# Four layers of attention and expert layers on one core: five kinds of work issued at another step or in another bank

## The chip, the cores and the metric

The kernel runs on one core of one Trainium2 chip. The metric is the time of one execution on the device in microseconds (us); the number given is the median of three runs. One further execution was taken by the hardware profiler.

## The reference

Eight sequences of 100 tokens, 128 wide, pass through four layers. Each layer is a cross attention to a context of 1444 rows (16 heads), then an expert layer, both added to x. Cut to what matters:

```python
x = x + _L0_xattn_ref(_layernorm(x), ctx_1024, mask_BxS2_bk0, ...)   # heads of 8, RMS norm of q and k, masked keys
x = x + _L0_ffn_ref(_layernorm(x), ...)      # 8 experts of 256, grouped top 2 of 8, silu(gate) * up
x = x + _L1_xattn_ref(_layernorm(x), ctx_1024, ...)                  # heads of 64
x = x + _L1_ffn_ref(_layernorm(x), ...)      # switch attention: 8 heads x 5 experts of 64, top 3
x = x + _L2_xattn_ref(_layernorm(x), ctx_1024, ctx_1024, ...)        # heads of 8
x = x + _L2_ffn_ref(_layernorm(x), ...)      # 16 experts of 64, top 4
x = x + _L3_xattn_ref(_layernorm(x), ctx_1024, ctx_1024, mask, ...)  # heads of 8, a mask over all scores
x = x + _L3_ffn_ref(_layernorm(x), ...)      # 8 experts of 192, top 2, capacity 512
```

An expert layer here is dense: every expert's hidden values are computed for all tokens ("up" products, then "down" products) and weighted by the router's result.

## The kernel before, in words

**Slots and steps.** The work of layer l on sequence b is one of 32 slots, s = 8 l + b. A slot has 48 steps: four groups of four heads, times twelve pieces of 128 context rows. In step j every engine runs the same loop body: TensorE computes the scores of its piece (line 1079, in layer 1 line 1072) into bank 0 or 1, ScalarE their exponential (line 1390; in layer 1 VectorE subtracts the maximum first, line 1946, and ScalarE follows with line 1378), TensorE the products with the values (line 1100 for four pieces at once at steps 2, 6 and 10 of a group, line 1125 in layer 1) into bank 4. Sixteen steps ahead (AHEAD) TensorE computes the same scores in another layout (line 1025, in layer 1 line 1023; "max product" below), and VectorE takes their maximum (line 1921, in layer 3 line 1917). The max products turn over banks 2, 3 and 5 (two banks in layer 1), so the max product of step j waits for the maximum of step j - 3.

**Side work.** Everything else is written as generators, one for each kind of work and engine, that yield the step at which the next piece is due, counted from the slot's start (a fraction is run in the next whole step). Weave.run (line 254) is called once per step and runs what is due, lane after lane: the attention's output and norm of the slot before (ffn), its experts, the last part of layer 1's expert layer (switch_out), then for coming slots the queries (prepare), keys and values. On TensorE side work stands at the end of a step, after the max product; on VectorE it stands ahead of the step's maximum. So the slot s carries the side work of p = s - 1 (ffn, experts) and of t = s + 1 (queries, values).

**Banks 6 and 7.** All side products go through these two PSUM banks. unit(bank, ...) (line 723) takes the bank's next turn: it waits until the turn before in the same bank has been read (the reader counts it up with emptied). The order of the turns is the order of TensorE's program, and a step whose turn comes too early makes TensorE, and with it all that stands behind, wait.

**What the change touches.** value_banks (line 102) gives the banks of the four value batches of three pieces, at steps 13, 16, 18 and 20 (TensorE line 767; ScalarE reads each one step later, line 1275). UPS (line 157) gives step and bank of each "up" product pair of the layer: TensorE at the step (line 887), ScalarE's tanh one step later (line 1346), VectorE's two products three and three and a half steps later (lines 1794 and 1797; the second is the one that reads the bank for the last time). DOWNS (line 160) gives the same for "down" units: TensorE at the step (lines 914 and 899), VectorE two steps later (line 1807 for layers 0 and 3, four additions for a unit of layer 0; line 1785 for layer 2, after four scalings, line 1775, at 37.8 to 39.5). pieces (line 164) merges the two lists of one engine by sorting (step, name, number), with these offsets. ffn on TensorE (line 820) holds layer 1's output projection at step 8 (line 828, eight products of two passes), which waits for oT, written by VectorE after the maximum of step 8 (wide_out, line 1954); and for the other layers the transposition of the norm at step 21 (norm_T, line 774, bank 7) and the router's product at 25. ffn on VectorE (line 1670) adds the projection to x, takes mean and variance (norm, line 1488: three instructions; POOL raises to the power -0.5, then VectorE normalizes) and copies the transposed norm (line 1712). The experts on TensorE wait for that copy at step 23 (line 878).

The lines that say it:

```python
UPS = {0: ((24, 6), (27, 7), (29, 6), (32, 7), (34, 6), (37, 7), (42, 7), (44, 6)),
DOWNS = {0: ((39, 6), (50, 7)), 2: ((41, 6),), 3: ((43, 6), (43, 7), (46, 6), (46, 7))}
    return sorted([(at + up, "up", i) for i, (at, _) in enumerate(UPS[l])] +
                  [(at + down, "down", k) for k, (at, _) in enumerate(DOWNS[l])])
```

Of the kernel before, what the change touches and what calls it, by code (L numbers as in the profile page):

```python
# [14 lines left out]
B = 8  # L15
# [42 lines left out]
def layer(s):  # L58
    return s // B


def elem(s):
    return s % B
# [36 lines left out]


def value_banks(t):
    return (6, 7, 6, 7) if t in (0, 2 * B, 2 * B + 1) else (6, 7, 7, 7)


def context_in(t):
# [43 lines left out]
def last_values(s):  # L150
# [3 lines left out]

UPS = {0: ((24, 6), (27, 7), (29, 6), (32, 7), (34, 6), (37, 7), (42, 7), (44, 6)),
       2: ((24, 6), (27, 7), (30, 6), (33, 7)),
       3: ((24, 6), (27, 7), (29, 6), (32, 7), (37, 6), (37, 7))}
DOWNS = {0: ((39, 6), (50, 7)), 2: ((41, 6),), 3: ((43, 6), (43, 7), (46, 6), (46, 7))}  # L160
HM = 6


def pieces(l, up, down):

    return sorted([(at + up, "up", i) for i, (at, _) in enumerate(UPS[l])] +
                  [(at + down, "down", k) for k, (at, _) in enumerate(DOWNS[l])])

# [23 lines left out]
class Marks:  # L192
# [16 lines left out]
    def did(self, name, *key, by=1):  # L209
        self.count[name] = self.count.get(name, 0) + by  # L210
        self.mark[(name,) + key] = self.count[name]
        return self.sem(name), by

    def seen(self, name, *key):
        return self.sem(name), self.known[0][(name,) + key] if self.known else 1
# [11 lines left out]
    def filled(self, *key):  # L227
        return self.sem(f"fill{self.unit[key][0]}"), 1

    def full(self, *key):  # L230
        bank, n = self.known[1][key] if self.known else (6, 1)
        return self.sem(f"fill{bank}"), n

    def emptied(self, *key):
        bank, n = self.known[1][key] if self.known else (6, 1)
        return self.sem(f"read{bank}"), 1

    def empty(self, *key):
        bank, n = self.known[1][key] if self.known else (6, 1)
        return self.sem(f"read{bank}"), n  # L240
# [26 lines left out]
def build(nc, a, known):  # L267
    with ExitStack() as ctx:
# [151 lines left out]
        def unit_ps(*key):  # L420
            return bank[st.bank_of(*key)]
# [290 lines left out]
        def _(pe):  # L712
            def busy(n):

                for _ in range(n):
                    pe.matmul(bank[1][:, 384:512], ones[:, :], ones[:, :], start=True, stop=True, skip_group_check=True)
# [6 lines left out]
            def unit(at, *key):  # L723

                n = st.take(at, *key)
                if n:
                    pe.wait_ge(st.sem(f"read{at}"), n)
                return bank[at]
# [42 lines left out]
            def norm_T(n, s, at):  # L771
                ps = unit(at, "xnT", n, s)
                pe.wait_ge(*seen(f"xn_{n}", s))
                pe.transpose(ps[:, 0:T], xn[n][:, :], ident[0:T, 0:T]).then_inc(*filled("xnT", n, s))
# [45 lines left out]
            def ffn(p):  # L820

                l = layer(p)
                if l == 1:
                    yield 8
                    ps = unit(7, "y", p)
                    pe.wait_ge(*seen("oT", p, GROUPS - 1))
                    for n in range(8):
                        mm = pe.matmul(ps[0:T, 0:D], oT[:, n * T:(n + 1) * T], w["wo", 1][:, n * 128:(n + 1) * 128],
                                       start=(n == 0), stop=(n == 7))
                    mm.then_inc(*filled("y", p))  # L830
                    yield 13
                    norm_T("F", p, 6)
                    yield from switch(p)
                    return
                yield 11
                if p == SLOTS - 1:
                    busy(4)
                ps = unit(7, "attnT", p)
                pe.wait_ge(*seen("attn", p))
                pe.transpose(ps[:, 0:T], attn[:, :], ident[0:T, 0:T]).then_inc(*filled("attnT", p))  # L840
                yield 14 if l == 0 else 13
                ps = unit(7, "y", p)
                pe.wait_ge(*empty("attnT", p))
                pe.matmul(ps[0:T, 0:D], attnT[:, :], w["wo", l][:, :], start=True, stop=True).then_inc(*filled("y", p))
                yield 21
                if p == SLOTS - 1:
                    busy(14)
                norm_T("F", p, 7)
                yield 25
                ps = unit(7, "logits", p)  # L850
                pe.wait_ge(*empty("xnT", "F", p))
                pe.matmul(ps[0:T, 0:MOE[l][0]], xnT["F"][:, :], w["gw", l][:, :], start=True, stop=True
                          ).then_inc(*filled("logits", p))
                if l == 3:
                    yield 35
                    ps = unit(6, "position", p)
                    pe.wait_ge(*seen("kept", p))
                    pe.matmul(ps[0:T, 0:8], before[0:T, 0:T], msk[:, 0:8], start=True, stop=False)
                    pe.matmul(ps[0:T, 0:8], ones[0:T, 0:T], acnt[:, :], start=False, stop=True).then_inc(*filled("position", p))
# [13 lines left out]
            def experts(p):  # L873
# [5 lines left out]
                for at, what, i in pieces(l, 0, 0):  # L879
                    if what == "up" or l != 2:  # L880
                        yield at
                    if what == "up":
                        ps = unit(UPS[l][i][1], "up", p, i)
                        for n, wn in ((0, "wa"), (1, "wb")):
# [5 lines left out]
                    elif l == 3 and i % 2 == 0:  # L890

                        ps = [unit(DOWNS[l][i + s][1], "down", p, i + s) for s in (0, 1)]
                        pe.wait_ge(*seen("hidden", p, downs[i][0]))
# [11 lines left out]
                    elif l != 3:  # L905
# [3 lines left out]
                        last, outs = downs[i]  # L909
                        ps = unit(DOWNS[l][i][1], "down", p, i)  # L910
                        pe.wait_ge(*(seen("scaled", p, last) if l == 2 else seen("hidden", p, last)))
# [238 lines left out]
            for ch in range(NCH):  # L1150
                mm = pe.matmul(ps[32 * ch:32 * ch + 32, 0:128], headsum[:, 0:128:4], ident[:, :], start=True, stop=True,
                               skip_group_check=True)
            mm.then_inc(*filled("expand"))
            side = Weave(lane((STEPS * (p + 1), ffn(p)) for p in range(SLOTS)),
                         lane((STEPS * (p + 1), experts(p)) for p in range(SLOTS) if layer(p) != 1),
                         lane((STEPS * (p + 1), switch_out(p)) for p in range(B, 2 * B)),
# [42 lines left out]
        def _(act):  # L1199
# [136 lines left out]
            def experts(p):  # L1336
                l = layer(p)
                for at, what, i in pieces(l, 1, 1):
                    if what == "up":
# [4 lines left out]
                        elif p and layer(p - 1) != 1:  # L1344
                            act.wait_ge(*full("down", p - 1, len(DOWNS[layer(p - 1)]) - 1))
                        act.activation(hm[:, i % HM, :], unit_ps("up", p, i)[:, 0:2 * T], ACT.Tanh, scale=0.5
# [118 lines left out]
        def _(dve):  # L1465
# [17 lines left out]
            def link(ins, order):  # L1483

                ins.then_inc(*did(order))
                return so_far(order)

            def norm(n, s, X, order, at, copy):
                m = link(V_.bn_stats(bn[n][:, :], X), order)
                yield at + 0.4  # L1490
                dve.wait_ge(*m)
                m = link(V_.bn_aggr(mv[n][:, :], bn[n][:, :]), order)
                yield at + 0.8
                dve.wait_ge(*m)
                V_.tensor_scalar(rstd[n][:, :], mv[n][:, 1:2], 1e-5, None, ALU.add).then_inc(*did(f"ln_var_{n}", s))  # L1495
                yield at + 2.4
                dve.wait_ge(*seen(f"ln_rstd_{n}", s))
                V_.tensor_scalar(xn[n][:, :], X, mv[n][:, 0:1], rstd[n][:, 0:1], ALU.subtract, ALU.mult
                                 ).then_inc(*did(f"xn_{n}", s))
                yield copy  # L1500
                dve.wait_ge(*full("xnT", n, s))
# [168 lines left out]
            def ffn(p):  # L1670
                l = layer(p)
                X = x[:, elem(p), :]
                F = "order_F"
                if l == 1:
                    yield 9
                    dve.wait_ge(*full("y", p))
                    V_.tensor_tensor(X, X, unit_ps("y", p)[0:T, 0:D], ALU.add).then_inc(*emptied("y", p))
                    yield 9.5
                    dve.wait_ge(*empty("y", p))
                    yield from norm("F", p, X, F, 9.5, 14)  # L1680
                    if p > B:
                        dve.wait_ge(*full("sw", p - 1, 3 * SE - 1))
                    V_.tensor_copy(xnT["F"][:, :], unit_ps("xnT", "F", p)[:, 0:T]).then_inc(*emptied("xnT", "F", p))
                    yield from switch(p)
                    return
# [12 lines left out]
                at = 15 if l == 0 else 14  # L1698
# [5 lines left out]
                m = link(V_.tensor_tensor(X, X, yb[:, :], ALU.add), F)  # L1704
                yield at + 1
                dve.wait_ge(*m)
                yield from norm("F", p, X, F, at + 1, 22)
                if p and layer(p - 1) != 1:
                    dve.wait_ge(*full("up", p - 1, MOE[layer(p - 1)][2] - 1))
                elif p:  # L1710
# [29 lines left out]
                at = 35.4 if l == 0 else 32.4  # L1740
# [349 lines left out]
```

## Time and profile before

| | |
|---|---|
| median of 3 runs | 2388.98 us (2387.08 to 2390.13) |
| the profiled execution | 2378.71 us, its span 2376.9 us |
| mean granted TensorE clock | 0.992 |
| TensorE busy | 2235.5 us, 94% |
| VectorE busy | 1785.3 us, 75% |
| ScalarE busy | 1227.5 us, 52% |
| POOL busy | 778.3 us, 33% |

PE is TensorE's matmuls, PEld its weight loads, DVE is VectorE, ACT ScalarE, POOL GpSimd. Times in a timeline count from the span's first instruction. The span is from the first to the last instruction; the execution's own time is 1.8 us more. "Idle before" is the time in which an engine did nothing before an instruction, and the arrow names what ended it. A product's end is modelled, so neighbouring products overlap in the rows.

### The profile page before, as it was taken

Reading aid. Unit: us, or ns where it says so; the run is one execution under the profiler, and the core shown is the slowest. Engines: PE = TensorE matmul, PEld = TensorE weight load, DVE = VectorE, ACT = ScalarE, POOL = GpSimd, SP = SyncE. Lnnn points to the kernel's source line nnn. Section 1 sums busy time; section 2 is a strip of 40 time slices with the busy share of each in tenths; the row PEclk is TensorE's granted clock in tenths of the full one; section 3 lists DMA queues with packets and bytes.
Section 4 is the critical chain, followed back from the end, with each engine's and each line's share of the span. In section 5 each row is a group of like instructions: output and inputs, shape, how many; then the busy total and the mean of one; then the engine's idle time right before and its main releaser. Section 6 shows DMA issues by size and latency. Waiting matters only on the chain.

```text
span 2376.9 us, 47948 instructions
## 1 busy us (share of the span) xinstructions
PE 2235.5 (94%) x17156; PEld 1390.7 (59%) x17156; DVE 1785.3 (75%) x4329; ACT 1227.5 (52%) x2725; POOL 778.3 (33%) x785
## 2 busy tenths in 40 slices
PE   7999999999999999999999898899999999999998
PEld 5565655665655555555555454565666666666666
DVE  5777777786777777777777677877778877777774
ACT  3766666554433333333333345666666666666553
POOL 3211111005556666565757574111111111111000
PEclk8999999999999999999999999999999999999999
DMA  5532222200001011010211133233223333332210
GB/s 136 173 102 71 62 71 56 68 24 36 27 23 49 23 49 45 27 45 27 71 36 36 35 80 128 71 111 78 73 77 94 84 83 80 82 81 79 63 31 3
DMA packets 56279, 154.12 MB, mean 65 GB/s; under 512 B 12732, under 2 KB 18948, under 8 KB 53484
## 3 DMA queue, kind: packets, MB, share of 16 engines
q1 hardware_dynamic: 56044, 151.06, 22.1%
q8 instruction: 138, 2.26, 0.4%
q14 instruction: 97, 0.79, 0.1%
HBM read 123.76 MB, written 27.06 MB: 63 GB/s over the span
## 4 chain that ended last, share of the span: by engine, by line
PE 72%; DVE 14%; ACT 6%; issue 6%; POOL 1%; DMA 0%; DVEq 0%; SPq 0%; ACTq 0%; POOLq 0%
PE bank L1072 10%; PE bank L1125 10%; PE bank L1100 7%; PE bank L1025 6%; PE bank L1079 6%; DVE mxp L1921 5%; PE bank L948 4%; PE bank L887 4%; PE bank L1023 3%; PE bank L767 3%; PE bank L1077 3%; PE bank L738 2%; PE bank L914 2%; PE bank L1113 2%; ACT P L1390 1%
## 5 line engine op out<-in xcount | busy, mean ns | idle before, releaser
L1921 DVE TENSOR_REDUCE mxp<-bank 100x1 f32<-100x482 f32 x1152 | 744.5, 654 | 252.1 <-PE bank L1025 148.1
L1390 ACT ACTIVATE P<-bank 128x400 f32<-128x400 f32 x1224 | 598.7, 505 | 555.0 <-PE bank L1079 505.4
L697 POOL TENSOR_TENSOR accP<-accP,P 128x400 f32<-128x400 f32 x352 | 366.6, 1041 | 315.1 <-ACT P L1378 278.4
L1025 PE MATMUL bank<-KS,qreg 97*128 97x482 bf16 x1152 | 425.4, 369 | 21.8 <-DVE mxp L1921 15.9
L1378 ACT ACTIVATE P<-P 128x400 f32<-128x400 f32 x312 | 167.3, 536 | 513.5 <-DVE P L1946 500.7
L1079 PE MATMUL bank<-qreg,KS 128*128 128x200 bf16 x2304 | 390.9, 251 | 9.5 <-ACT qreg L1407 6.2
L1917 DVE CUSTOM_DVE_ANT_0 early<-bank,early 100x482 f32<-100x482 f32 x384 | 246.7, 656 | 93.6 <-PE bank L1025 87.3
L1125 PE MATMUL bank<-P,vreg 128*128 128x400 f32 x768 | 313.0, 503 | 0.6 <-issue 0.2
L1079 PEld LDWEIGHTS bank<-qreg,KS 128*128 128x128 bf16 x2304 | 208.6, 100 | 166.2 <-ACT P L1390 46.8
L1100 PE MATMUL bank<-P,vreg 128*32 128x300 f32 (+1 forms) x4608 | 258.2, 341 | 1.1 <-ACT P L1390 0.6
L1946 DVE TENSOR_TENSOR P<-bank,shifts 128x400 f32<-128x400 f32 x288 | 164.7, 572 | 123.8 <-PE bank L1072 121.6
L599 POOL TENSOR_TENSOR rstd_S<-rstd_S,half_power 100x1 f32<-100x1 f32 x32 | 17.6, 550 | 644.0 <-DVE rstd_S L1495 644.0
L1100 PEld LDWEIGHTS bank<-P,vreg 128*32 128x32 f32 x4608 | 124.7, 109 | 142.3 <-issue 57.0
L1125 PEld LDWEIGHTS bank<-P,vreg 128*128 128x128 f32 x768 | 141.2, 190 | 101.0 <-issue 10.9
L1072 PE MATMUL bank<-kreg,ctxT 128*128 128x400 f32 x384 | 163.4, 507 | 0.3
L1072 PE MATMUL bank<-qt_odd,ctxT 128*128 128x400 f32 x384 | 163.1, 506 | 0.3
L1025 PEld LDWEIGHTS bank<-KS,qreg 97*128 97x128 bf16 x1152 | 117.2, 102 | 46.1 <-DVE mxp L1921 24.3
L948 PE MATMUL bank<-switch_w,xnT_F 128*100 128x512 f32 x240 | 123.7, 597 | 12.9 <-ACT vreg L1275 7.8
L608 POOL TENSOR_TENSOR kreg<-kreg,kpreg 128x482 f32<-128x482 f32 x66 | 74.5, 1129 | 172.2 <-ACT kpreg L1262 89.1
L1077 PE MATMUL bank<-lifts,early 100*128 100x400 bf16 x384 | 128.9, 336 | 0.5 <-ACT P L1390 0.5
L667 POOL TENSOR_TENSOR early<-early 100x512 f32<-100x512 f32 x96 | 121.8, 1269 | 17.3 <-DVEq L1852 17.1
L613 POOL TENSOR_TENSOR kpreg<-kreg,kpreg 128x482 bf16<-128x482 f32 x66 | 71.0, 1079 | 72.7 <-ACT kpreg L1267 72.5
(257 smaller groups left out, 3413.9 us busy)
## 6 DMA issues: line engine op xcount, KB each, us to landing
KS<-scratch_k SPq DMA_DIRECT2D x288, 90.4 KB
KS<-scratch_odd SPq DMA_DIRECT2D x288, 90.4 KB
ctxT<-in_ctxT SPq DMA_DIRECT2D x31, 768.0 KB, 4.3
scratch_k<-kpreg SPq DMA_DIRECT2D x11, 1084.5 KB, 4.8
scratch_odd<-kpreg SPq DMA_DIRECT2D x11, 1084.5 KB, 5.1
switch_w<-in_swq SPq DMA_DIRECT2D x8, 1280.0 KB, 5.4
switch_w<-in_swv SPq DMA_DIRECT2D x8, 1280.0 KB, 5.8
vreg<-in_ctxN SPq DMA_DIRECT2D x8, 768.0 KB, 4.2
```

The costliest lines, as they stand in the source:

```text
L697: pool.tensor_tensor(dst, dst, src, ALU.add).then_inc(*did("p_added", s, g, c))
L948: pe.matmul(ps[0:T, :], xnT["F"][:, :], src[:, k * 512:(k + 1) * 512], start=True, stop=True).then_inc(*filled("sw", p, n))
L1025: mm = pe.matmul(dst, qreg[0:BIAS_ROW + 1, t % 2, own], KS[0:BIAS_ROW + 1, h // 2, cols], start=True, stop=True)
L1072: mm = pe.matmul(ps[0:CW, 0:GW], ctxT[s % 2][:, cols], qt[s % 2][:, g * GW:(g + 1) * GW], start=True, stop=not lifted)
L1077: pe.matmul(ps[0:CW, 0:GW], absent[s % 2][:, cols], eyes[0:T, :, :], start=True, stop=False)
L1079: mm = pe.matmul(ps[0:CW, 2 * T * n:2 * T * (n + 1)], KS[:, 2 * g + n, cols], QS[s % 2][:, 2 * g + n, :], start=(l != 3), stop=(l != 3 or ...
L1100: mm = pe.matmul(bank[4][32 * r:32 * r + 32, lo:hi], V[s % 2][:, c, v:v + 32], P[0:CW, (g * CT + c) % P_SLOTS, lo:hi], start=(u == 0 and l ...
L1125: mm = pe.matmul(bank[4][:, 0:GW], ctxN[s % 2][:, c, :], P[0:CW, (g * CT + c) % P_SLOTS, :], start=(c == 0), stop=(c == CT - 1))
L1378: act.activation(P[0:CW, n, :], P[0:CW, n, :], ACT.Exp).then_inc(*did("exp", s, g, c))
L1390: act.activation(P[0:CW, n, :], bank[c % 2][0:CW, 0:GW], ACT.Exp).then_inc(*did("exp", s, g, c))
L1917: V_.tensor_tensor_reduce(masked[:, n % 2, :], src, absent[t % 2][:, ch * CH:(ch + 1) * CH], 1.0, LOWEST, ALU.add, ALU.max, mxp[:, GH * g ...
L1921: V_.reduce_max(mxp[:, GH * g + i, ch:ch + 1], src, AX).then_inc(*did("max_chunk", t, n))
```

## The change

Five edits, none of which adds or removes an instruction. The fourth value batch of layers 2 and 3 (all but the first two sequences of layer 2) goes to bank 6 instead of 7. Layer 0's sixth up pair is issued at step 38 instead of 37, and layer 2's down unit at 43 instead of 41. Layer 1's output projection is issued at step 9 instead of 8, VectorE's addition of it at 10 and its norm's first part at 10.5 instead of 9 and 9.5; the norm's normalization stays in step 12. Layer 0's norm is transposed at step 22 instead of 21 and copied at 23 instead of 22.

```diff
@@ -100,7 +100,7 @@
 
 
 def value_banks(t):
-    return (6, 7, 6, 7) if t in (0, 2 * B, 2 * B + 1) else (6, 7, 7, 7)
+    return (6, 7, 6, 7) if t in (0, 2 * B, 2 * B + 1) else (6, 7, 7, 7) if layer(t) == 0 else (6, 7, 7, 6)
 
 
 def context_in(t):
@@ -154,10 +154,10 @@
 
 
 
-UPS = {0: ((24, 6), (27, 7), (29, 6), (32, 7), (34, 6), (37, 7), (42, 7), (44, 6)),
+UPS = {0: ((24, 6), (27, 7), (29, 6), (32, 7), (34, 6), (38, 7), (42, 7), (44, 6)),
        2: ((24, 6), (27, 7), (30, 6), (33, 7)),
        3: ((24, 6), (27, 7), (29, 6), (32, 7), (37, 6), (37, 7))}
-DOWNS = {0: ((39, 6), (50, 7)), 2: ((41, 6),), 3: ((43, 6), (43, 7), (46, 6), (46, 7))}
+DOWNS = {0: ((39, 6), (50, 7)), 2: ((43, 6),), 3: ((43, 6), (43, 7), (46, 6), (46, 7))}
 HM = 6
 
 
@@ -821,7 +821,7 @@
 
                 l = layer(p)
                 if l == 1:
-                    yield 8
+                    yield 9
                     ps = unit(7, "y", p)
                     pe.wait_ge(*seen("oT", p, GROUPS - 1))
                     for n in range(8):
@@ -842,7 +842,7 @@
                 ps = unit(7, "y", p)
                 pe.wait_ge(*empty("attnT", p))
                 pe.matmul(ps[0:T, 0:D], attnT[:, :], w["wo", l][:, :], start=True, stop=True).then_inc(*filled("y", p))
-                yield 21
+                yield 22 if l == 0 else 21
                 if p == SLOTS - 1:
                     busy(14)
                 norm_T("F", p, 7)
@@ -1672,12 +1672,12 @@
                 X = x[:, elem(p), :]
                 F = "order_F"
                 if l == 1:
-                    yield 9
+                    yield 10
                     dve.wait_ge(*full("y", p))
                     V_.tensor_tensor(X, X, unit_ps("y", p)[0:T, 0:D], ALU.add).then_inc(*emptied("y", p))
-                    yield 9.5
+                    yield 10.5
                     dve.wait_ge(*empty("y", p))
-                    yield from norm("F", p, X, F, 9.5, 14)
+                    yield from norm("F", p, X, F, 9.6, 14)
                     if p > B:
                         dve.wait_ge(*full("sw", p - 1, 3 * SE - 1))
                     V_.tensor_copy(xnT["F"][:, :], unit_ps("xnT", "F", p)[:, 0:T]).then_inc(*emptied("xnT", "F", p))
@@ -1704,7 +1704,7 @@
                 m = link(V_.tensor_tensor(X, X, yb[:, :], ALU.add), F)
                 yield at + 1
                 dve.wait_ge(*m)
-                yield from norm("F", p, X, F, at + 1, 22)
+                yield from norm("F", p, X, F, at + 1, 23 if l == 0 else 22)
                 if p and layer(p - 1) != 1:
                     dve.wait_ge(*full("up", p - 1, MOE[layer(p - 1)][2] - 1))
                 elif p:
```

## Rows read from the trace of the kernel before

**Rows 1.** The page: busy time, share of the span and instructions of each engine.

```profile
PE 2235.5 (94%) x17156; PEld 1390.7 (59%) x17156; DVE 1785.3 (75%) x4329; ACT 1227.5 (52%) x2725; POOL 778.3 (33%) x785
```

**Rows 2.** Waits of TensorE: who waited for whom, us in total, times, longest.

```profile
PE bank L774 <- ACT vreg L1275: 15.4, 20, 0.8
...
PE bank L887 <- DVE hm L1797: 13.8, 13, 1.6
PE bank L828 <- DVE oT L1954: 9.5, 8, 1.4
...
PE bank L914 <- DVEq L1780: 6.1, 8, 0.9
...
PE bank L774 <- DVE kreg L1529: 0.8, 1, 0.8
```

**Rows 3.** Timeline, slot 18, steps 21, 22: start, us, engine, line, operation, [idle before].

```profile
1575.20 0.37 PE L1025 MATMUL bank<-KS,qreg 97*128 97x482 bf16 x1
...
1575.80 0.49 ACT L1275 ACTIVATE vreg<-bank 128x384 f32<-128x384 f32 x1
...
1576.34 0.30 PE L774 MATMUL bank<-ident,xn_F 100*128 100x100 f32 x1 [0.77 <-ACT vreg L1275]
...
1576.48 0.34 PE L1079 MATMUL bank<-qreg,KS 128*128 128x200 bf16 x2
```

**Rows 4.** Timeline, slot 10, steps 8 and 9: TensorE and VectorE.

```profile
760.59 0.37 PE L1023 MATMUL bank<-kpreg,qreg 128*128 128x482 bf16 x1
...
761.57 0.36 DVE L1954 TENSOR_TENSOR oT<-bank,over_sums 128x200 f32<-128x200 f32 x1
...
762.07 1.96 PE L828 MATMUL bank<-wide_w,oT 128*100 128x128 f32 x16 [1.12 <-DVE oT L1954]
...
763.87 0.84 PE L1072 MATMUL bank<-kreg,ctxT 128*128 128x400 f32 x2
...
765.22 0.37 PE L1023 MATMUL bank<-kpreg,qreg 128*128 128x482 bf16 x1
...
765.42 1.03 PE L806 MATMUL bank<-xnT_S,wide_w 128*128 128x100 f32 x8
```

**Rows 5.** Timeline, slot 18, steps 41 and 42: TensorE and VectorE.

```profile
1598.22 0.37 PE L1025 MATMUL bank<-KS,qreg 97*128 97x482 bf16 x1
1598.26 0.65 DVE L1921 TENSOR_REDUCE mxp<-bank 100x1 f32<-100x482 f32 x1
...
1599.38 1.96 PE L914 MATMUL bank<-qt_odd,hm 128*100 128x128 f32 x16 [0.79 <-DVEq L1780]
...
1601.18 0.34 PE L1079 MATMUL bank<-qreg,KS 128*128 128x200 bf16 x2
```

**Rows 6.** Timeline of TensorE alone, slot 1, steps 37 to 42.

```profile
155.51 1.14 PE L887 MATMUL bank<-xnT_F,early 128*128 128x100 f32 x8 [1.58 <-DVE hm L1797]
...
158.16 1.91 PE L914 MATMUL bank<-early,hm 128*100 128x128 f32 x16
...
161.33 0.88 PE L1100 MATMUL bank<-P,vreg 128*32 128x300 f32 x16
162.14 1.14 PE L887 MATMUL bank<-xnT_F,early 128*128 128x100 f32 x8
```

**Rows 7.** Timeline of VectorE alone, the same stretch.

```profile
155.10 0.35 DVE L1797 TENSOR_TENSOR hm<-hm,bank 128x200 f32<-128x200 f32 x1
...
157.35 0.35 DVE L1797 TENSOR_TENSOR hm<-hm,bank 128x200 f32<-128x200 f32 x1
...
160.49 0.66 DVE L1921 TENSOR_REDUCE mxp<-bank 100x1 f32<-100x482 f32 x1 [1.15 <-PE bank L1025]
...
161.66 0.74 DVE L1807 SCALAR_TENSOR_TENSOR x<-bank,comb,x 100x128 f32<-100x128 f32 x2 [0.24 <-DVE hm L1797]
...
162.88 0.73 DVE L1807 SCALAR_TENSOR_TENSOR x<-bank,comb,x 100x128 f32<-100x128 f32 x2
```

**Rows 8.** One stretch: us, busy of PE, PEld, DVE, ACT, POOL, PEclk, DMA share, GB/s.

```profile
219.56:222.97 3.41, 3.41 (x27) 1.93 (x26) 2.39 (x7) 0.73 (x2) 0.00 (x0) 0.50 0.90 282
```

## The prediction

> **What bounds the kernel now.** I read the busy times of the page first: TensorE is busy for 94% of the span, VectorE for 75% [rows 1]. So TensorE's own order of work sets the end, and what can be won without removing work is the 6% in which it stands. The waits of TensorE come next, because they name who ended each stop [rows 2]. The reader is to see that four of the five rows are stops at a fixed step of a slot, repeated 7 to 20 times: line 774 behind ScalarE's copy of values, line 828 behind VectorE's oT, line 914 behind VectorE's scaling, line 887 behind VectorE's hm. Then I took the timeline around one stop of each kind [rows 3 to 7], to see what TensorE does next once that stop is gone, and whether the engine it waited for has caught up by then. Last I read the granted clock in stretches [rows 8].
>
> Two habits of the rows are used below. A stop costs more than its idle figure, because a product's end is modelled: after a max product begins, the next product normally begins 0.20 us later (765.22 to 765.42 [rows 4]), not after its 0.37 us. And a released product starts about 0.06 us after VectorE's instruction ends (155.10 + 0.35 to 155.51 [rows 6, 7]).
>
> **The change part by part.** No instruction and no DMA is added or removed; five kinds of work are issued at another place, and none on SP's or POOL's queue moves. POOL's power of the norm stays at step 11 in layer 1 and at 16 in the others.
>
> *Last values in bank 6 (layers 2 and 3).* The transposition of the norm (line 774, bank 7) stands behind the fourth value batch, which is in the same bank and is read by ScalarE only after the exponentials of step 21 [rows 3]. In the other bank the batch is no longer in its way: the bank's previous read is that of step 19. From the max product at 1575.20 to the next step's scores at 1576.48 it is 1.28 us; without the stop 0.20 + 0.14 (1576.34 to 1576.48) = 0.34. That frees 0.94 us in each of 14 slots (17 to 30): **13.2 us** (by the idle alone, 0.77, it would be 10.8: the lower bound). What is late next: the query transposes of step 22 now take bank 6 after that batch, but ScalarE's read ends at 1576.29 [rows 3], and TensorE has step 22's scores, shift, max and values to do before. I cost that at nothing; if the cover were gone, it would be the old stop again.
>
> *Layer 0's norm a step later.* Same stop, six more of the 20 of the row (slots 1 to 6), and slot 7, where it is VectorE's read of a query bank, 0.8 us [rows 2]. The transposition itself moves to step 22, so again 0.94 in six slots and 0.8 + 0.14 in the seventh: **6.6 us**. The wait that could take its place: line 878 at step 23 wants VectorE's copy, which now stands at step 23 too. Between lie eight query transposes and the scores and max of step 23, so I take nothing; the bounds are 0 and all of the 6.6.
>
> *Layer 1's output projection.* At step 8 it stands behind oT, which VectorE writes after step 8's maximum. At step 9 TensorE first does the step's scores, values and max: 765.42 - 763.87 = 1.55 us [rows 4]. The products would then be ready at 760.59 + 0.20 + 1.55 = 762.34, and oT ends at 761.57 + 0.36 = 761.93, so the stop goes. They began 762.07 - 760.59 - 0.20 = 1.28 late; eight slots have 9.5 us of idle [rows 2]. In slot 16 (layer 2 attention) a step is short, and I take 0.4 there instead of its 1.4. So 9.5 - 1.0 + 7 x 0.17 = **9.7 us**. VectorE gets the addition in step 10 and three norm instructions in step 11; POOL's power waits for the third, the normalization at step 12 for POOL. They lie beside TensorE's qh and score products. Bounds: idle alone, less one VectorE instruction of 0.36 in each slot, 9.5 - 2.9 = 6.6; all eight stops with their modelled ends, 10.9.
>
> *Layer 2's down products at 43.* The stop is 0.79 us, 1599.38 - 1598.22 - 0.20 = 0.96 with its modelled end [rows 5]. It doesn't go whole: step 42's max product uses the bank of step 39's maximum, which VectorE reads until 1598.91 [rows 5]. Some 0.4 us come back there, so 0.57 in eight slots [rows 2]: **4.6 us**. Bounds: a whole maximum of 0.65 comes back, 8 x 0.31 = 2.5; nothing does, 7.7.
>
> *The sixth pair at 38.* This one I expect to lose. TensorE's stop at step 37 (1.58 us [rows 6]) goes, but the down products at 39 stand behind VectorE's read of the fifth pair: 157.35 + 0.35 + 0.06 = 157.76 instead of 158.16 [rows 6, 7], so only 0.41 us of it arrive. Then VectorE's own order turns against it. Its list puts a pair at +3 and a down unit at +2: 37 + 3 = 40 came ahead of 39 + 2 = 41, while 38 + 3 = 41 ties, and in the sorted list "down" stands before "up". So the four additions of the down unit, two in step 41 and two in 42, come ahead of both products of the sixth pair, and the seventh pair (step 42, same bank 7) waits for the second of them. Worked out from slot 1: the maximum of step 40 starts 0.41 earlier and ends at 160.49 - 0.41 + 0.66 = 160.74; the additions begin there, the third 162.88 - 161.66 = 1.22 later, the last two take 0.73, the pair's two products about 0.74 like two additions [rows 7]: 163.43, and 163.49 on TensorE. It was 162.14 [rows 6]: 1.35 later, after a stop of 163.49 - (162.14 - 0.41) = 1.76 us. The smaller stops at 37 in slots 6 and 7 don't change that end, which hangs on VectorE alone; in slot 8 a step of layer 1 covers it. I take 1.3 us in seven slots: a **loss of 9.1 us**. Bounds: the 0.41 arrives in full beside it, 7 x 0.94 = 6.6; one instruction of 0.35 more, 11.9.
>
> *The clock.* In slot 2 the granted clock was 0.50, the level of 1.2 GHz, from 219.56 to 222.97 [rows 8], just after the stop at step 37; slots 3 and 5 have one such stretch each. At half rate 3.41 us can cost up to 1.7. A stop of 1.76 us at step 42 can do the same, so I take as many stretches as before: nothing, with bounds of three fewer (-5.1 us) and four more (+6.8).
>
> **Sum.** 13.2 + 6.6 + 9.7 + 4.6 = 34.1 won, 9.1 lost: 25.0 us. The profiled execution took 2378.71 (span 2376.9) and lies 10.3 below the median of 2388.98; the difference is carried over: 2353.7 for a profiled execution, **2364.0** as the median.
>
> **The rivals.**
> *No new stop.* If VectorE's order doesn't hold the seventh pair, the sixth gains instead: 0.41 in seven slots (2.9) and the three slow stretches (5.1), so 34.1 + 8.0 = 42.1: 2346.9. Against it stands the tie in the sorted list.
> *VectorE takes it back (the slower side).* What is freed could return as waits for maxima banks, since VectorE, not TensorE's order, would feed the next max product. If all of it returns and the loss at step 42 stays, the time is 2388.98 + 9.1 = 2398; with half returned 2381. It decides from 25.0 of 34.1 returned, 73%. Against it: VectorE's 75% [rows 1] and its idle 1.15 us ahead of a maximum in the very stretch where it is latest [rows 7].
> The Trainium skill's page "Perfetto Trace Analysis", section "Identifying the Most-Contended Engine", speaks for this rival: it says that a matmul's busy share misleads, that TensorE's headroom is better read from its weight loads, and that the engine with the highest occupancy is to be improved first. By that, with weight loads at 59% and VectorE at 75%, moving TensorE's stops would win nothing. The stops of rows 2 speak against it.
> *Layer 0's norm stalls at 23.* Its 6.6 us come back: 2370.6.
>
> **How the numbers follow.** The forecast has 0.70, no new stop 0.10, VectorE 0.10, the norm's stall 0.10. Range 2351 to 2374: the forecast with the bounds of the pair, the clock and the freed stops not all on one side, and the third rival; left out are most of the first and all of the second. About 0.2% (4.8 us) is what a measurement of this kernel can tell from no change. Faster: 0.70 + 0.10 + 0.10 and 0.02 of VectorE's case; the same 0.03, slower 0.05 of it.
>
> **What would show it.** In the changed trace the waits of line 774 for ScalarE's copy and of 914 are gone, line 828 keeps one in slot 16. Line 887 keeps about seven waits for hm of some 1.7 us, at step 42 and no longer at 37, and VectorE's four additions stand ahead of the sixth pair's products there. Line 887 without such waits would make the pair's step wrong; a sum of waits of lines 1023 and 1025 for maxima that grows by over 10 us would make VectorE the answer.

## The result, and the profile after

The changed kernel takes 2355.74 us (median of 4 runs, 2351.97 to 2359.07), the kernel before beside it 2388.03 (4 runs, 2385.84 to 2390.13): ratio 0.9872, 95% interval 0.9855 to 0.9889, so 32.3 us faster. The forecast was 2364.0, from 25.0 us. The profiled execution of the changed kernel took 2359.07 us, its span 2357.3 at a mean granted clock of 0.988 (before: 0.992).

The page's busy times, to be set beside [rows 1]:

```profile
PE 2239.5 (95%) x17156; PEld 1402.1 (59%) x17156; DVE 1787.7 (76%) x4329; ACT 1226.2 (52%) x2725; POOL 778.9 (33%) x785
```

The counts are the same and the busy times nearly so: the time came out of TensorE's stops. The waits of TensorE show which; these are the five largest, with columns as in [rows 2]:

```profile
PE bank L1025 <- DVE mxp L1921: 21.8, 37, 1.5
PE bank L887 <- DVE hm L1797: 16.0, 13, 1.7
PE bank L948 <- ACT vreg L1275: 7.8, 7, 1.8
PE bank L1079 <- ACT qreg L1407: 6.2, 10, 1.0
PE bank L887 <- ACT qreg L1294: 6.1, 20, 0.4
```

Three of the rows of before are gone from it: line 774 behind the values (15.4), line 914 behind VectorE's scaling (6.1) and line 828 behind oT (9.5, of which one wait of 0.8 is left). Line 887 behind hm still has 13 waits and went from 13.8 to 16.0. Line 1025, the max product behind VectorE's maxima, is now at 21.8 in 37 waits. It was the longest row of before, which [rows 2] leave out:

```profile
PE bank L1025 <- DVE mxp L1921: 15.9, 25, 1.5
```

A small part of what was freed comes back there; most of the growth belongs to the pair's step, as e1 and e2 show below.

**One stop of each kind.** First the last values in bank 6. The timeline of the kernel before, TensorE and one read of ScalarE, slot 18, the end of step 20 and the first products of step 21 (the columns are those of [rows 3]):

```profile
1573.65 0.48 ACT L1275 ACTIVATE vreg<-bank 128x384 f32<-128x384 f32 x1
1573.75 0.37 PE L1025 MATMUL bank<-KS,qreg 97*128 97x482 bf16 x1
1574.19 1.00 PE L767 MATMUL bank<-wv,ctxT 128*128 128x144 f32 x6
1575.03 0.33 PE L1079 MATMUL bank<-qreg,KS 128*128 128x200 bf16 x2
```

and the same place of the changed kernel, to the end of step 21:

```profile
1578.12 0.37 PE L1025 MATMUL bank<-KS,qreg 97*128 97x482 bf16 x1
1578.32 0.90 PE L767 MATMUL bank<-wv,ctxT 128*128 128x144 f32 x6
1579.06 0.34 PE L1079 MATMUL bank<-qreg,KS 128*128 128x200 bf16 x2
1579.23 0.37 PE L1025 MATMUL bank<-KS,qreg 97*128 97x482 bf16 x1
1579.44 0.25 PE L774 MATMUL bank<-ident,xn_F 100*128 100x100 f32 x1
1579.52 0.34 PE L1079 MATMUL bank<-qreg,KS 128*128 128x200 bf16 x2
```

At step 21, from max product to next scores, 1.28 us [rows 3] became 1579.52 - 1579.23 = 0.29: 0.99 won, as forecast (0.94). But step 20 became shorter too, 1575.03 - 1573.75 = 1.28 against 1579.06 - 1578.12 = 0.94. The batch itself had stood behind ScalarE's read of the batch of step 18, in the same bank 7, which ends at 1573.65 + 0.48 = 1574.13, 0.06 before the batch begins; no idle stands in its row, since of the 0.44 us from the max product's start to the batch's only 0.07 is left when the product's modelled end (1574.12) is taken off. The wait is seen from start to start alone.

Layer 1's projection in the changed kernel, slot 10, TensorE (the matching place is [rows 4]):

```profile
775.09 0.37 PE L1023 MATMUL bank<-kpreg,qreg 128*128 128x482 bf16 x1
775.29 1.91 PE L828 MATMUL bank<-wide_w,oT 128*100 128x128 f32 x16
777.04 1.03 PE L806 MATMUL bank<-xnT_S,wide_w 128*128 128x100 f32 x8
```

and the write of oT in VectorE's timeline:

```profile
774.52 0.35 DVE L1954 TENSOR_TENSOR oT<-bank,over_sums 128x200 f32<-128x200 f32 x1
```

The products follow the max product at once; oT had ended at 774.87, 0.42 before them. The forecast had 0.41 of room (762.34 against 761.93).

Layer 2's down products, TensorE, slot 18, steps 42 and 43 (compare [rows 5]):

```profile
1601.99 0.38 PE L1025 MATMUL bank<-KS,qreg 97*128 97x482 bf16 x1 [0.18 <-DVE mxp L1921]
...
1603.95 0.36 PE L1025 MATMUL bank<-KS,qreg 97*128 97x482 bf16 x1
1604.15 1.91 PE L914 MATMUL bank<-qt_odd,hm 128*100 128x128 f32 x16
1605.89 0.34 PE L1079 MATMUL bank<-qreg,KS 128*128 128x200 bf16 x2
```

The stop is gone, and the max product of step 42 waits for a maximum, as foreseen.

Now the loss. TensorE of the changed kernel in slot 5, steps 41 and 42; the seventh pair of [rows 6] is its last line:

```profile
425.71 0.88 PE L1100 MATMUL bank<-P,vreg 128*32 128x300 f32 x16
428.24 1.14 PE L887 MATMUL bank<-xnT_F,early 128*128 128x100 f32 x8 [1.64 <-DVE hm L1797]
```

VectorE in the same stretch (compare [rows 7]):

```profile
424.88 0.66 DVE L1921 TENSOR_REDUCE mxp<-bank 100x1 f32<-100x482 f32 x1 [1.09 <-PE bank L1025]
425.45 0.73 DVE L1807 SCALAR_TENSOR_TENSOR x<-bank,comb,x 100x128 f32<-100x128 f32 x2
426.10 0.65 DVE L1921 TENSOR_REDUCE mxp<-bank 100x1 f32<-100x482 f32 x1
426.66 0.73 DVE L1807 SCALAR_TENSOR_TENSOR x<-bank,comb,x 100x128 f32<-100x128 f32 x2
427.42 0.36 DVE L1794 SCALAR_TENSOR_TENSOR hm<-hm,bank 128x200 f32<-128x200 f32 x1
427.82 0.36 DVE L1797 TENSOR_TENSOR hm<-hm,bank 128x200 f32<-128x200 f32 x1
```

Four additions stand ahead of the pair's two products. The second product ends at 428.18 and TensorE goes on at 428.24. From the start of the maximum to that end it is 3.30 us; the forecast had worked out 163.43 - 160.08 = 3.35.

**The clock.** Stretches of half clock follow the new stop, longer than those of before [rows 8]. Columns: us, busy of PE, PEld, DVE, ACT, POOL, PEclk, DMA share, GB/s. First layer 0's slots as a whole, then the stretches in slots 1, 4 and 7 of the changed kernel:

```profile
60.00:560.00 500.00, 459.08 (x4240) 302.23 (x4240) 379.28 (x963) 308.48 (x701) 73.93 (x69) 0.96 0.27 76
...
163.16:169.98 6.82, 6.82 (x37) 5.81 (x36) 2.38 (x6) 2.26 (x6) 0.00 (x0) 0.50 0.00 1
...
361.10:367.90 6.80, 6.80 (x34) 6.11 (x35) 2.32 (x5) 1.64 (x5) 0.00 (x0) 0.50 0.01 2
...
545.40:548.80 3.40, 3.40 (x19) 3.01 (x19) 1.66 (x4) 1.22 (x4) 0.00 (x0) 0.51 0.00 0
```

The same 500 us of the kernel before:

```profile
60.00:560.00 500.00, 460.68 (x4303) 300.91 (x4304) 389.88 (x987) 314.10 (x714) 84.47 (x81) 0.99 0.27 78
```

In slots 1 to 7, slots 1, 2, 4 and 6 have 6.8 us of it at steps 42 to 46, slot 6 has 3.4 more at step 18, slot 7 has 3.4, slots 3 and 5 have none; before, slots 2, 3 and 5 had 3.4 each. This is why the profiled execution shows 19.6 us and not 30.

**Slot lengths.** The distance from the first score product of a slot to that of the next, worked out from each timeline, prices the parts one by one. A slot with a stretch of half clock is marked *:

| slot | before | after | pair back (e1) | pair first (e3) |
|---|---|---|---|---|
| 1 | 61.52 | 65.04* | 60.57 | 60.65 |
| 3 | 65.26* | 64.04 | 64.33* | 62.78 |
| 4 | 63.59 | 67.16* | 62.65 | 62.73 |
| 5 | 65.22* | 63.96 | 64.28* | 62.77 |
| 7 | 54.36 | 56.59* | 53.69 | 53.70 |
| 8 | 97.33 | 97.85 | 97.63 | 97.63 |
| 10 | 108.79 | 107.48 | 107.47 | 107.47 |
| 18 | 53.93 | 51.76 | 51.77 | 51.77 |
| 28 | 60.30 | 59.15 | 59.15 | 59.15 |

One stretch of 3.4 us costs some 1.6 (slot 5 against 4, before: 65.22 - 63.59), one of 6.8 costs 3.2 (slot 4 against 5, after: 67.16 - 63.96).

### The profile page after: what moved, and what is told of

Read it like the earlier page. It is cut to its first block, busy times and chain, and to the rows that moved or that the text cites. A ratio compares the mean times of both kernels' runs of the same rounds, so it can differ in the third digit from the quotient of the medians.

```text
span 2357.3 us, 47948 instructions
## 1 busy us (share of the span) xinstructions
PE 2239.5 (95%) x17156; PEld 1402.1 (59%) x17156; DVE 1787.7 (76%) x4329; ACT 1226.2 (52%) x2725; POOL 778.9 (33%) x785
## 4 chain that ended last, share of the span: by engine, by line
PE 72%; DVE 15%; ACT 5%; issue 5%; POOL 1%; DMA 0%; SPq 0%; DVEq 0%; ACTq 0%; POOLq 0%
PE bank L1072 10%; PE bank L1125 10%; PE bank L1100 7%; PE bank L1025 7%; PE bank L1079 6%; DVE mxp L1921 5%; PE bank L948 4%; PE bank L887 4%; PE bank L1023 3%; PE bank L767 3%; PE bank L1077 3%; PE bank L738 2%; PE bank L914 2%; PE bank L1113 2%; ACT P L1390 1%
## 5 line engine op out<-in xcount | busy, mean ns | idle before, releaser
L1025 PE MATMUL bank<-KS,qreg 97*128 97x482 bf16 x1152 | 428.9, 372 | 27.0 <-DVE mxp L1921 21.8
L1072 PEld LDWEIGHTS bank<-qt_odd,ctxT 128*128 128x128 f32 x384 | 68.5, 191 | 45.7 <-issue 39.1
```

Of the source, the lines that this page charges most:

```text
L1025: mm = pe.matmul(dst, qreg[0:BIAS_ROW + 1, t % 2, own], KS[0:BIAS_ROW + 1, h // 2, cols], start=True, stop=True)
L1072: mm = pe.matmul(ps[0:CW, 0:GW], ctxT[s % 2][:, cols], qt[s % 2][:, g * GW:(g + 1) * GW], start=True, stop=not lifted)
```

## The experiments

The change has five parts that touch different slots. So the pair is undone in the changed kernel (e1) and done alone (e2), its cause is taken away (e3), the other four are done alone (e4 to e7, one run each, read by slots), and last a further stop is tried (e8). None of these leaves out any of the computation.

**e1: the sixth pair back at 37**, in the changed kernel.

```diff
-UPS = {0: ((24, 6), (27, 7), (29, 6), (32, 7), (34, 6), (38, 7), (42, 7), (44, 6)),
+UPS = {0: ((24, 6), (27, 7), (29, 6), (32, 7), (34, 6), (37, 7), (42, 7), (44, 6)),
```

> The changed kernel with layer 0's sixth pair back at step 37; all else as changed. Theory (the pair's move costs): the stop of 1.64 us at step 42 goes and the one of 1.58 us at step 37 returns, and because the down products hang on VectorE in both, slots 1 to 7 are each 1.3 us shorter than in the changed kernel where the granted clock is the same, 8.9 us together. The four slow-clock stretches of 6.8 us in those slots fall back to about three of 3.4 us, worth up to 8 us more. So 2337 to 2348 us against 2355.7. Rival (the pair's move wins, since its stops at 37 are gone): about 9 us longer, 2365.

Measured: 2340.96 us (2337.14 to 2343.44, 4 runs; before beside it 2385.97, 13 runs), ratio 0.9818 (0.9795 to 0.984). The waits of line 887 are those of before again:

```profile
PE bank L887 <- DVE hm L1797: 13.8, 13, 1.6
```

Without the pair's step the change is 14.8 us better. Step by step, slot 5 of the changed kernel against slot 4 of this one (neither has a stretch of half clock): step 37 -2.72, step 38 +2.00, step 39 +0.38, step 42 +1.71, step 44 -0.12, together 1.31 us a slot, 9.2 us in seven slots. Slot 8 has 0.22 more (97.85 against 97.63). The rest of the 14.8, some 5 us, has the direction of the clock: slots 1 to 7 have three stretches of 3.4 us here (marked * for 3 and 5), as before. Line 1025's waits for maxima fall from 21.8 to 17.2 us; the other four parts added only 1.3 to the 15.9 of before.

**e2: the pair's step alone**, in the kernel before.

```diff
-UPS = {0: ((24, 6), (27, 7), (29, 6), (32, 7), (34, 6), (37, 7), (42, 7), (44, 6)),
+UPS = {0: ((24, 6), (27, 7), (29, 6), (32, 7), (34, 6), (38, 7), (42, 7), (44, 6)),
```

> The kernel before with nothing but the sixth pair at step 38. Theory: seven stops of about 1.6 us at step 42, slots 1 to 7 each 1.3 us longer clock apart, 8.9 us, and slow-clock stretches as long as in the changed kernel: 2395 to 2408 us against 2388. Rival (the stops at 37 were pure loss): 9 us shorter, 2379.

Measured: 2397.2 us (2381.32 to 2409.31, 10 runs), ratio 1.0034 (1.0002 to 1.0067): slower, if little. The waits of line 887 are those of the changed kernel, with one of 1.64 to 1.72 at step 42 of slots 1 to 6 and 1.33 in slot 7:

```profile
PE bank L887 <- DVE hm L1797: 16.0, 13, 1.7
```

The spread of 28 us is of this kernel's clock: three runs at a mean granted 0.995 took 2381.3 to 2381.7, one at 0.989 2398.1, two at 0.982 2409.0 and 2409.3. Against runs of before at the nearest clock it is 4 us more (0.995 to 0.994) to 14 (both at 0.986). The slots say it more sharply: slot 7, without a stretch of half clock in either profile, is 1.28 longer than before (55.64 to 54.36), slot 8 0.22. In the profiled one layer 0's slots look like those of the changed kernel:

```profile
60.00:560.00 500.00, 453.00 (x4193) 297.76 (x4193) 374.31 (x951) 307.76 (x699) 71.94 (x65) 0.96 0.26 75
```

**e3: the pair at 38, but "up" ahead of "down" on a tie**, in the changed kernel. If VectorE's order holds the seventh pair, this alone must take the stop at 42 away. (The edit adds a line, so the line numbers below are one higher.)

```diff
-                  [(at + down, "down", k) for k, (at, _) in enumerate(DOWNS[l])])
+                  [(at + down, "down", k) for k, (at, _) in enumerate(DOWNS[l])],
+                  key=lambda one: (one[0], one[1] == "down", one[2]))
```

> The changed kernel, but where a pair and a down unit are due at the same step the pair comes first in the sorted list; only VectorE's order in layer 0's steps 41 and 42 differs. Theory (the tie makes the stop): no wait of line 887 for hm at step 37 or 42 over 0.3 us, slots 1 to 7 each 1.6 to 1.7 us shorter than in the changed kernel at equal clock, 11.6 us, and no slow-clock stretch in them at steps 42 to 46: 2333 to 2344 us. Rival (VectorE is simply late there, whatever its order): a stop over 1 us stays at step 42 and the time is within 4 us of 2355.7.

Measured: 2336.86 us (2335.41 to 2338.32, 4 runs), ratio 0.9802 (0.9781 to 0.9822): the best kernel here. VectorE in slot 5, the stretch of the rows above:

```profile
409.59 0.66 DVE L1922 TENSOR_REDUCE mxp<-bank 100x1 f32<-100x482 f32 x1 [1.09 <-PE bank L1026]
410.17 0.35 DVE L1795 SCALAR_TENSOR_TENSOR hm<-hm,bank 128x200 f32<-128x200 f32 x1
410.44 0.65 DVE L1922 TENSOR_REDUCE mxp<-bank 100x1 f32<-100x482 f32 x1
411.01 0.35 DVE L1798 TENSOR_TENSOR hm<-hm,bank 128x200 f32<-128x200 f32 x1
411.59 1.51 DVE L1808 SCALAR_TENSOR_TENSOR x<-bank,comb,x 100x128 f32<-100x128 f32 x4 [0.23 <-DVE hm L1798]
```

and TensorE, from the max product of step 38 to that of step 44:

```profile
404.40 0.38 PE L1026 MATMUL bank<-KS,qreg 97*128 97x482 bf16 x1 [0.85 <-DVE mxp L1922]
...
410.43 0.88 PE L1101 MATMUL bank<-P,vreg 128*32 128x300 f32 x16
411.41 1.14 PE L888 MATMUL bank<-xnT_F,early 128*128 128x100 f32 x8
...
413.94 0.36 PE L1026 MATMUL bank<-KS,qreg 97*128 97x482 bf16 x1 [0.20 <-DVE mxp L1922]
```

The products come first, the additions after, and the seventh pair starts 0.98 after the values instead of 2.53. That shows the cause of the loss: the order of a list. Where the expectation had 1.6 to 1.7 us a slot from the changed kernel at equal clock, slots 5 and 3 give 63.96 - 62.77 = 1.19 and 64.04 - 62.78 = 1.26. The remainder went where the two waits for maxima show, above all that of 0.85 at step 38, which comes as soon as TensorE no longer stops at 37. (By the kernel's list of turns another product takes one of the three banks at step 38, so the max product there waits for the maximum of step 36, two steps back and not three.) Against e1, slot 4 has -2.72 at step 37, +2.02 at 38, +0.38 at 39: 0.32 reaches step 40, and steps 42 (+0.17, the pair's bank, read until 411.36) and 44 (+0.23, a maximum) give it back. So at equal clock the pair at 38 wins nothing over 37 (62.73 against 62.65). What it does win is the clock: its profile has no stretch of half clock in slots 1 to 7, where e1's has three (slots 2, 3, 5). The other profiles say the same: the six with the pair at 37 (before, e1, e4 to e7) have three or four stretches in these slots, the two with the pair at 38 and the tie as it was (the changed kernel, e2) six, and e3 and e8, with the tie turned, none. The window of e3:

```profile
60.00:560.00 500.00, 467.21 (x4358) 304.40 (x4358) 396.62 (x1000) 317.08 (x722) 88.57 (x85) 1.00 0.27 78
```

Three times 1.6 is 4.8, less 0.08 a slot 4.2; the medians lie 4.1 apart, with ratios to before whose intervals overlap, so that e3 beats e1 is likely and not settled; that both beat the change as made is.

**e4: the last values in bank 6 alone**, in the kernel before.

```diff
-    return (6, 7, 6, 7) if t in (0, 2 * B, 2 * B + 1) else (6, 7, 7, 7)
+    return (6, 7, 6, 7) if t in (0, 2 * B, 2 * B + 1) else (6, 7, 7, 7) if layer(t) == 0 else (6, 7, 7, 6)
```

> The kernel before with nothing but the last value batch of layers 2 and 3 in bank 6. Theory: the 14 stops of line 774 in slots 17 to 30 go (0.94 us each), and the batch itself starts earlier at step 20, for it no longer waits for the read of step 19 in bank 7 (0.2 to 0.3 us more): slots 18 to 22 and 25 to 30 each 1.1 to 1.3 us shorter, 16 to 17 us together, slots 1 to 15 unchanged clock apart. Rival (step 20's part belongs to the moved down unit): 0.94 a slot, 13.2 us.

Measured, one run: 2368.02 us. Slots 17 to 30 are shorter by 17.0 us together. In slot 18 (53.93 to 52.60) step 20 gives 0.34 and step 21 0.98; in slot 27, of layer 3, 0.16 and 0.99. The 14 waits of line 774 in these slots are gone, the six of layer 0 are left:

```profile
PE bank L774 <- ACT vreg L1275: 4.6, 6, 0.8
```

**e5: layer 0's norm alone**, in the kernel before.

```diff
-                yield 21
+                yield 22 if l == 0 else 21
...
-                yield from norm("F", p, X, F, at + 1, 22)
+                yield from norm("F", p, X, F, at + 1, 23 if l == 0 else 22)
```

> The kernel before with nothing but layer 0's norm transposed at step 22 and copied at 23. Theory: the seven stops of line 774 in slots 1 to 7 go, 0.94 us each in slots 1 to 6 and 0.8 to 1.0 in slot 7 clock apart, 6.6 us; the other slots unchanged; no new wait at step 23. Rival (the experts' wait for the copy at step 23 takes it back): slots 1 to 7 as before.

Measured, one run: 2378.53 us. Slots 4 and 6 are 0.96 and 0.95 shorter, slot 7 0.67 (step 21 -0.99, steps 22 and 23 +0.15 and +0.17), slot 8 is 0.30 longer, most of it at step 23 (+0.26): 6 x 0.96 + 0.67 - 0.30 = 6.1 us. No wait of line 878 appears in its place, and what makes slot 8 longer is not shown.

**e6: layer 1's projection alone**, in the kernel before.

```diff
-                    yield 8
+                    yield 9
...
-                    yield 9
+                    yield 10
...
-                    yield 9.5
+                    yield 10.5
...
-                    yield from norm("F", p, X, F, 9.5, 14)
+                    yield from norm("F", p, X, F, 9.6, 14)
```

> The kernel before with nothing but layer 1's output projection and its addition a step later. Theory: no wait of line 828 in slots 9 to 15, 0.75 us left in slot 16; slots 9 to 15 each 1.3 to 1.5 us shorter, 10.1 us with slot 16's 0.4. Rival (VectorE's three norm instructions of step 11 delay the next subtraction): slots 9 to 15 shorter by 1.0 or less, with waits of line 1023 or 1072 behind VectorE in steps 10 to 13.

Measured, one run: 2372.64 us. Slot 9 is 1.54 shorter, slots 10 to 14 1.33 each, slot 15 1.45, slot 16 0.41: 10.0 us.

**e7: layer 2's down products alone**, in the kernel before.

```diff
-DOWNS = {0: ((39, 6), (50, 7)), 2: ((41, 6),), 3: ((43, 6), (43, 7), (46, 6), (46, 7))}
+DOWNS = {0: ((39, 6), (50, 7)), 2: ((43, 6),), 3: ((43, 6), (43, 7), (46, 6), (46, 7))}
```

> The kernel before with nothing but layer 2's down unit at step 43. Theory by the slots of the changed kernel (2.16 us shorter, of which the bank's move alone made 1.31): 0.85 us in each of slots 17 to 24, 6.8 us, and not the 0.57 and 4.6 us that were forecast: at step 41 0.95, back at step 42 0.35, and 0.2 more at step 46, where the addition to x has left VectorE's steps 42 and 43 for 45. Rival (the two moves work together): 0.57 a slot, 4.6 us, and the rest appears only with both.

Measured, one run: 2377.79 us. Slots 18 to 23 are 0.85 shorter, slot 24 0.75; in slot 18 step 41 gives -2.75, step 43 +1.75 (the products themselves), step 42 +0.36, step 46 -0.21. Line 1025's small stop at step 46 (0.14 before) is what step 46 no longer has. With slot 17 taken like its neighbours (its clock fell in this run), some 6.6 us.

**e8: the first pair of layer 2 a step later**, in e3. The row of line 887 behind ScalarE's qreg (6.1 us in 20 waits, all at step 24) is one of the stops at a fixed step that are left, and the same remedy is tried on its layer 2 part. (The longer ones, not tried, are 0.99 us of the max product at step 34 in slots 17 to 22, and in slots 1 to 5 0.97 of the scores at step 12 and 0.79 of the up pair at step 32.)

```diff
-       2: ((24, 6), (27, 7), (30, 6), (33, 7)),
+       2: ((25, 6), (27, 7), (30, 6), (33, 7)),
```

> The changed kernel with the pair first in the sorted list, and layer 2's first up pair at step 25 instead of 24. Theory: the wait of 0.36 us for ScalarE's copy of the queries (line 1294) at step 24 goes in the eight slots of layer 2, 0.4 to 0.5 us each, 3.6 us: 2331 to 2336 us against 2336.9 with the pair first alone. Rival (the wait is moved: the second pair of the bank at step 30 then waits for VectorE): nothing won, within 1 us of 2336.9 at the same clock.

Measured: 2340.61 us (2336.62 to 2342.17, 4 runs; before beside it 2383.24, 7 runs), ratio 0.9823 (0.9797 to 0.9848): no gain over e3, and 3 to 4 us more at equal mean clock (0.991 and 0.992). Its waits, the two rows of line 888:

```profile
PE bank L888 <- DVE hm L1798: 6.4, 13, 0.8
...
PE bank L888 <- ACT qreg L1295: 3.4, 12, 0.4
```

The stops at step 24 of layer 2 are gone (20 waits to 12), and line 888 has seven more waits for hm than e3's 6 (4.8 us). They stand at step 33 of slots of layer 2; slot 18:

```profile
1567.65 0.37 PE L1026 MATMUL bank<-KS,qreg 97*128 97x482 bf16 x1
1568.25 1.14 PE L888 MATMUL bank<-xnT_F,wide_w 128*128 128x100 f32 x8 [0.23 <-DVE hm L1798]
```

Step 24 is 1.50 shorter and step 25 1.30 longer, 0.20 won; steps 32 and 33 are 0.13 and 0.38 longer. The slot loses 0.31 (51.77 to 52.08). The rival named the outcome, but not the place: it looked for the wait at step 30, in the moved pair's own bank. The pair at 33 waits for the second pair, which was not moved. The first pair's second product on VectorE now comes 1.47 us later (31.49 us after the slot's start, 30.02 in e3) and pushes what stands behind it, so that the second pair's last product ends 0.31 later. It is the changed kernel's loss in small: a product moved on TensorE moves another in VectorE's list, and a pair that needs the bank waits.

## Why the prediction was right

The sign, the size and the place of each stop came out as forecast, and the time fell into the range; the sum was 25.0 us, the difference of the medians 32.3. By slot lengths at full clock:

| part | forecast | measured |
|---|---|---|
| last values in bank 6 | 13.2 | 17.0 (e4) |
| layer 0's norm | 6.6 | 6.1 (e5) |
| layer 1's projection | 9.7 | 10.0 (e6) |
| layer 2's down at 43 | 4.6 | 6.6 (e7) |
| sixth pair at 38 | -9.1 | -9.4: 7 x 1.31, from slot 5, and 0.22 in slot 8 (e1) |
| sum | 25.0 | 30.3 |

Runs at the same mean clock agree with the measured sum: at 0.991 the kernel before took 2382.3 to 2383.2 (three runs of the experiments), the changed one 2352.0 and 2353.1, some 30.3 less. The other 2 us of the 32.3 are within what the clocks of the runs differ; no run separates them. So the forecast was 5.3 us short by parts, 3.8 in the value batch and 2.0 in layer 2's down products, with 0.5 the other way in the other three parts together.

**Last values: mis-sized.** The step "the bank's previous read is that of step 19" was right, and it had a second use that the forecast passed by: in bank 7 the batch of step 20 stood behind that very kind of read. It is worth 0.34 a slot in layer 2 and 0.16 in layer 3. The stop itself, with its modelled end, was 0.99 for 0.94. Nothing came at step 22, as assumed. The lower bound, the idle alone, would have been 6 us short.

The Trainium skill's page "Perfetto Trace Analysis", section "Optimizing Tensor Performance", says that independent groups of products should rotate through different PSUM banks, so that one group's reading out lies beside the next group's products. The trace agrees: 17.0 us for one digit in a tuple of banks.

**Layer 0's norm: right**, with slot 7 at 0.67 for 0.94 and 0.30 lost in slot 8, on which the forecast had no term. The rival (a stall at 23 that takes all back) falls with e5.

**Layer 1's projection: right**, with its 0.42 of room at oT and 0.41 left for slot 16.

**Layer 2's down: mis-sized** by 0.28 a slot. The stop gave 1.00 (0.96 forecast), step 42 took 0.36 (0.4), and step 46 gave 0.21 that had no term.

**The sixth pair: right in its mechanism.** 0.32 reaches step 40 (0.41 forecast), then the additions hold the seventh pair for 1.64 (1.76). Slot 8, which the forecast took for covered, lost 0.22. e3 shows that the loss hangs on the tie in the sorted list: of the 1.31 a slot, 1.19 to 1.26 go with the tie alone. The rival "no new stop" falls as a forecast, and its price was too high even with the tie turned: in the profiles e3's pair wins the three stretches of clock that it counted (4.8 of its 5.1), and none of its 2.9.

**The clock: right in kind, wrong in length.** "As many stretches as before" was three of 3.4 us; the profile of the changed kernel has four of 6.8 and two of 3.4 in slots 1 to 7 (one of them at step 18 of slot 6), 34.0 us for 10.2, about 11 us of time by the prices above. In the medians it shows less, because the kernel before has such runs too: its profiled execution (0.992) lay 10 us under the median, and in the experiments its runs of 2387 us and more had clocks of 0.986 to 0.988.

**The slower rival fell.** The waits for maxima of lines 1023 and 1025 grew by 5.9 us in all, less than the 10 set as its sign, and the five at step 38 (4.3 us) come with the pair's step alone (in e2 line 1025's row went from 15.9 to 20.4). The Trainium skill's page "Perfetto Trace Analysis", section "Identifying the Most-Contended Engine", has the engine with the highest occupancy improved first, with TensorE's headroom judged by its weight loads or by the share of its peak that it reaches; by the weight loads of [rows 1] that would be VectorE. The traces speak otherwise: the change has a ratio of 0.9872 and e3 one of 0.9802 with VectorE's busy time unchanged (1785.3 before, 1787.7 and 1785.6). Yet it is VectorE that took back e3's remainder and what e8 won: as a bound of single steps the rule's engine is there.

## What to carry to other kernels

A stop that repeats at a fixed step can be bought back by moving the turn, or by giving it another bank; before moving, follow the reader of that bank through its own list, ties included, because the work moved may come behind something that it stood ahead of. Price a removed stop from start to start of the neighbouring products, not by its printed idle, and look at the turns before and after it in the same bank. Compare parts by the length of the stages they touch, at equal granted clock; the total of one run can hide a gain of 1%.

## What was not expected of the hardware

One and the same kernel spread over 28 us (e2, 2381.32 to 2409.31), in step with its mean granted clock (0.995 to 0.982). In slots 1 to 7 the half clock begins in the profiles at, or soon after, a stop of 1.3 us or more: that of step 37 before, of step 42 after (1.33 in slot 7), and once that of 1.87 at step 16 of slot 6 (452.06, then half clock from 453.29). But not every such stop has one: with equal stops of 1.64, slots 1 and 4 of the changed kernel show 6.8 us of it and slot 5 none, and the stop in slot 6 stands in e3 too without one. In slots 1 to 5 of e3, where no stop is over 0.98, no stretch was seen. Elsewhere no long stop was needed: in slot 0 of the changed kernel the half clock begins at 88.06 us, at step 26, and TensorE's longest idle in the 10 us before it was 0.37; in slot 16 it begins at 1426.09, after one of 0.98. So in slots 1 to 7 the stretches went when the stops went (e3, e8), but what decides whether one comes was not tried.
